# An expert layer's tile loop written out: 39 single tiles in place of ten turns of four

## The chip, the cores and the metric

The kernel runs on one core of a Trainium2 chip, as one launch. The metric is the device time of that launch in microseconds (us), the median of several runs. The core has five engines that run their own instruction streams beside each other: TensorE (PE; its weight loads are shown as PEld), VectorE (DVE), ScalarE (ACT), GpSimd (POOL) and SyncE (SP). They meet only at semaphores. Transfers are issued by SP or POOL and carried out by the core's 16 DMA engines.

## The reference, cut to what matters

The whole is a small language model: an embedding of 4 x 512 tokens to 256 features, a stick-breaking attention, a mixture of experts, a causal attention and two layers of windowed attention with a gated network. The change touches the mixture of experts alone:

```python
router_logits = einsum('td,de->te', x_flat, moe_router)        # 2048 tokens, 8 experts
topk_logits, topk_idx = top_k(router_logits, 2)
topk_weights = softmax(topk_logits)
# the 4096 (token, expert) pairs sorted by expert: x_sort, group_sizes
w13_out = ragged_dot(x_sort, moe_w13, group_sizes)             # 256 -> 2*512, the expert's own weights
gate, up = split(w13_out, [512])
hidden = silu(gate) * up
out_dispatch = ragged_dot(hidden, moe_w2, group_sizes)         # 512 -> 256
out_flat = zeros.at[token_ids_sort].add(out_dispatch * w_sort)
```

## The kernel before, in words

The program is four blocks, one after the other, with a meeting of all engines between them (lines 199, 411, 817 and 1292 open them): embedding, stick-breaking attention, experts, and all the remaining attention and feed-forward layers. Every block but the experts is written out in full, instruction by instruction; the experts block (function `experts`, from line 691) has the only loops that run on the chip.

At its start the experts block has SP raise 11 semaphores by one turn's worth (line 821), load the router's weights (line 822) and then all experts' weights (lines 824 and 825), which stay in the tile `big`. PE turns the normalized tokens and multiplies them by the router (lines 990 and 1002), DVE finds the two best experts of a token and gives each (token, expert) pair a slot in a list sorted by expert, in which each expert's part begins at a multiple of 128. POOL scatters the tokens to these slots of `moe_in` in HBM, 32 indirect transfers (line 848). With 4096 pairs and 8 experts the list needs at most (4096 + 8*127) // 128 = 39 tiles of 128 rows; `MOE_TILES` is rounded up to a multiple of `MOE_STEP` = 4, so it is 40. `moe_tile_e` holds the expert's number for each tile.

Then the tiles are worked off in ten turns of four tiles. Each engine runs its own loop (`Fori`, lines 827, 850, 930, 961, 1014). In a turn:

- SP loads four tiles (512 KB, line 829) into `moe_x_in` in one transfer, as soon as PE has turned the fourth tile of the turn before.
- PE, per tile: turns x (`turn_in`, 2 transposes, line 1019), multiplies by the gate half and the up half of the expert's first weights (`widen`, line 1025, 4 matmul records each), turns the hidden rows (`turn_hidden`, 4 transposes, line 1033) and multiplies by the second weights (`narrow`, line 1041, 8 records). The order is skewed by one tile: gate of tile u, turn_in of tile u+1, turn_hidden of tile u-1, up of tile u, load of the next expert's number into a register (`load_expert`, line 1047), narrow of tile u-1. The skew lives within a turn: it starts anew with `load_expert(0)` and `turn_in(0)` and ends with `turn_hidden(3)` and `narrow(3)`, and the next turn's first `turn_in` stands behind that `narrow`.
- ACT copies the turned x out of PSUM (line 965), takes silu of the gate (line 976) and copies the turned hidden rows (line 970). DVE multiplies silu(gate) by up (line 935) and copies the result to `moe_y_out` (line 941).
- POOL stores four tiles (512 KB, line 852) to `moe_out` in HBM once all four are there.

Waits inside the loops compare a semaphore with a register (the class `Signal` works out the value from the turn's number); that is what the 11 raised semaphores are for. The block ends when POOL has seen all stores land (line 853) and every engine has executed a DRAIN and met the others. The next block begins with POOL gathering the rows of `moe_out` by slot (line 1370), DVE adding them to the stream (line 1403), then normalizing.

Of the kernel before, what the change touches and what calls it, by code (L numbers as in the profile page):

```python
# [32 lines left out]
MOE_STEP = 4  # L33
MOE_TILES = -(-MOE_TILES // MOE_STEP) * MOE_STEP
# [7 lines left out]


class Signal:

    def __init__(self, ctx, nc, name, per):
        self.sem = ctx.enter_context(nc.semaphore(name))  # L50
        self.per = per
        self.passed = 0

    def at(self, i, n):
        assert -self.per < n <= self.per, (n, self.per)
        return i * self.per + ((self.passed + 1) * self.per + n)
# [654 lines left out]
def experts(nc, bank, share, slot, ident, xT, xn_all, router_w, big, xs, ys, router, w13, w2, next_loads, loaded_ca):  # L711
# [5 lines left out]

    K = MOE_STEP
    STEPS = MOE_TILES // K
# [6 lines left out]
    with ExitStack() as ctx:  # L726
        def st(name, shape, dt=F32):
            return ctx.enter_context(nc.sbuf_tensor(f"moe_{name}", shape, dt))

        def signal(name, per):  # L730
            return Signal(ctx, nc, f"moe_{name}", per)
# [45 lines left out]

        x_loaded = signal("x_loaded", 16)
        x_ps = signal("x_ps", K)
        x_done = signal("x", K)  # L780
        gate_ps = signal("gate_ps", K)
        up_ps = signal("up_ps", K)
        gated = signal("gated", K)
        hid = signal("hid", K)
        hidT_ps = signal("hidT_ps", K)
        hidT_done = signal("hidT", K)
        down_ps = signal("down_ps", K)
        y_done = signal("y", K)
        stored = sem("stored")
        every = [x_loaded, x_ps, x_done, gate_ps, up_ps, gated, hid, hidT_ps, hidT_done, down_ps, y_done]  # L790
# [26 lines left out]
        with nc.Block() as block:  # L817
            @block.sync
            def _(sp):
                for s in every:  # L820
                    sp.sem_inc(s.sem, s.per)
                sp.dma_start(router_w[:, :, :], router.rearrange("(c p) n -> p c n", p=P)).then_inc(loaded_router, 16)
                for e in range(MOE_E):
                    sp.dma_start(W13[:, e], w13[e].rearrange("(c p) n -> p c n", p=P)).then_inc(loaded_w, 16)
                    sp.dma_start(W2[:, e], w2[e].rearrange("(c p) n -> p c n", p=P)).then_inc(loaded_w, 16)
                sp.wait_ge(scattered, 16 * 2 * NT)
                with sp.Fori(0, STEPS) as j:
                    sp.wait_ge(x_ps.sem, x_ps.at(j, 0))
                    sp.dma_start(x_in[:, :, :], xs_tiles[:, bass.ds(K * j, K), :]).then_inc(x_loaded.sem, 16)
                for dst, src in next_loads:  # L830
                    sp.dma_start(dst, src if len(src.shape) == 2 and src.shape[0] == P
                                 else src.rearrange("(c p) n -> p c n", p=P)).then_inc(loaded_ca, 16)

            @block.gpsimd
            def _(pool):
# [14 lines left out]
                with pool.Fori(0, STEPS) as j:  # L850
                    pool.wait_ge(y_done.sem, y_done.at(j, K))
                    pool.dma_start(ys_tiles[:, bass.ds(K * j, K), :], y_out[:, :, :]).then_inc(stored, 16)
                pool.wait_ge(stored, 16 * STEPS)

            @block.vector
            def _(dve):
# [73 lines left out]
                with dve.Fori(0, STEPS) as j:  # L930
                    def hide(u):
                        dve.wait_ge(gated.sem, gated.at(j, u + 1))
                        dve.wait_ge(up_ps.sem, up_ps.at(j, u + 1))
                        dve.wait_ge(hidT_ps.sem, hidT_ps.at(j, u + 1 - 2))
                        dve.tensor_tensor(hidden[u % 2][:], ps_up[u % 2][:], act_gate[u % 2][:],  # L935
                                          ALU.mult).then_inc(hid.sem, 1)

                    def copy_y(u):
                        dve.wait_ge(down_ps.sem, down_ps.at(j, u + 1))
                        dve.wait_ge(stored, j * 16)  # L940
                        dve.tensor_copy(y_out[:, u, :], ps_y[u % 2][:, 0:D]).then_inc(y_done.sem, 1)

                    for u in range(K):
                        hide(u)
                        if u >= 1:
                            copy_y(u - 1)
                    copy_y(K - 1)

            @block.scalar
            def _(act):  # L950
# [10 lines left out]
                with act.Fori(0, STEPS) as j:  # L961
                    def copy_x(u):
                        act.wait_ge(x_ps.sem, x_ps.at(j, u + 1))
                        act.wait_ge(up_ps.sem, up_ps.at(j, u + 1 - 2))
                        act.activation(x_inT[u % 2][:], ps_xT[:, 0:D], ACT.Copy).then_inc(x_done.sem, 1)  # L965

                    def copy_hidden(u):
                        act.wait_ge(hidT_ps.sem, hidT_ps.at(j, u + 1))
                        act.wait_ge(down_ps.sem, down_ps.at(j, u + 1 - 2))
                        act.activation(hiddenT[u % 2][:], ps_hT[:], ACT.Copy).then_inc(hidT_done.sem, 1)  # L970

                    copy_x(0)
                    for u in range(K):
                        act.wait_ge(gate_ps.sem, gate_ps.at(j, u + 1))
                        act.wait_ge(hid.sem, hid.at(j, u + 1 - 2))
                        act.activation(act_gate[u % 2][:], ps_gate[u % 2][:], ACT.Silu).then_inc(gated.sem, 1)  # L976
                        if u + 1 < K:
                            copy_x(u + 1)
                        if u >= 1:
                            copy_hidden(u - 1)  # L980
                    copy_hidden(K - 1)

            @block.tensor
            def _(pe):
# [29 lines left out]
                with pe.Fori(0, STEPS) as j:  # L1014
                    def turn_in(u):
                        pe.wait_ge(x_loaded.sem, x_loaded.at(j, 16))
                        pe.wait_ge(x_done.sem, x_done.at(j, u))
                        for c in range(C):
                            last = pe.transpose(ps_xT[:, c * P:(c + 1) * P], x_in[:, u, c * P:(c + 1) * P], ident[:])
                        last.then_inc(x_ps.sem, 1)  # L1020

                    def widen(u, part, ps, done):
                        for c in range(C):
                            w = W13[:, bass.ds(expert[u], 1), c, part * MOE_F:(part + 1) * MOE_F]
                            last = pe.matmul(ps[u % 2][:], x_inT[u % 2][:, c * P:(c + 1) * P],  # L1025
                                             w.rearrange("p e f -> p (e f)"), start=(c == 0), stop=(c == C - 1))
                        last.then_inc(done.sem, 1)

                    def turn_hidden(u):
                        pe.wait_ge(hid.sem, hid.at(j, u + 1))  # L1030
                        pe.wait_ge(hidT_done.sem, hidT_done.at(j, u))
                        for c in range(FCH):
                            last = pe.transpose(ps_hT[:, c * P:(c + 1) * P], hidden[u % 2][:, c * P:(c + 1) * P],
                                                ident[:])
                        last.then_inc(hidT_ps.sem, 1)

                    def narrow(u):
                        pe.wait_ge(hidT_done.sem, hidT_done.at(j, u + 1))
                        pe.wait_ge(y_done.sem, y_done.at(j, u + 1 - 2))
                        for c in range(FCH):  # L1040
                            last = pe.matmul(ps_y[u % 2][:, 0:D], hiddenT[u % 2][:, c * P:(c + 1) * P],
                                             W2[:, bass.ds(expert[u], 1), c, :].rearrange("p e f -> p (e f)"),
                                             start=(c == 0), stop=(c == FCH - 1))
                        last.then_inc(down_ps.sem, 1)

                    def load_expert(u):
                        expert.append(pe.value_load(tile_e[0:1, bass.ds(K * j + u, 1)], min_val=0, max_val=MOE_E - 1))

                    expert = []
                    load_expert(0)  # L1050
                    turn_in(0)
                    for u in range(K):
                        pe.wait_ge(x_done.sem, x_done.at(j, u + 1))
                        pe.wait_ge(gated.sem, gated.at(j, u + 1 - 2))
                        widen(u, 0, ps_gate, gate_ps)
                        if u + 1 < K:
                            turn_in(u + 1)
                        if u >= 1:
                            turn_hidden(u - 1)
                        pe.wait_ge(hid.sem, hid.at(j, u + 1 - 2))  # L1060
                        widen(u, 1, ps_up, up_ps)
# [993 lines left out]
```

## Time and profile before

| | |
|---|---|
| time, median of 3 runs | 1801.87 us (1801.68 to 1802.32) |
| the profiled execution: its own time | 1800.87 us |
| the profiled execution: span from first to last instruction | 1799.3 us |
| PE busy, of the span | 1546.2 us (86%) |
| mean granted clock of PE | 0.949 |
| experts block | about 393 to 737 us of the span |
| of it the loop, first to last PE instruction | 472.30 to 728.90 us |

Times in rows are us from the span's start unless marked ns. In a timeline a row has start, duration, engine, line of the kernel, operation, output<-input, how many were merged, and in square brackets how long the engine had been idle and what ended that. "issue" there means that the engine waited for nothing the profile shows. A trailing q (PEldq, POOLq, SPq) marks what the engine's sequencer itself executes. The granted clock is a share of 2.4 GHz. The first table of rows has a stretch of the attention block, then turns two to ten of the experts' loop.

### The profile page before, as it was taken

The numbers are of one execution on the slowest core, as the hardware profiler recorded it, in microseconds if no ns is written. First come the engines' busy times: TensorE is split into PE (matmuls) and PEld (weight loads), VectorE is DVE, ScalarE is ACT, GpSimd is POOL, SyncE is SP. The second block draws the span as 40 slices with busy tenths as digits, with TensorE's granted clock in tenths as the row PEclk, the third lists the DMA queues.
The fourth block names the chain that finished last, engine by engine and source line by source line (L and its number), as shares of the span: only waits on it lengthen the run. The fifth ranks groups of instructions, "written<-read, shape, count | busy, mean of one in ns | idle before, by whom it ended". The sixth has DMA issues, their size and how long they took to land.

```text
span 1799.3 us, 26916 instructions
## 1 busy us (share of the span) xinstructions
PE 1546.2 (86%) x9156; PEld 962.8 (54%) x9157; DVE 929.6 (52%) x2545; ACT 848.7 (47%) x2043; POOL 416.8 (23%) x287
## 2 busy tenths in 40 slices
PE   3799999872499999398988697899999999999997
PEld 3456565552255555145555464556565656565664
DVE  2367777852011111255545566757575757566641
ACT  1477767640122222145555454564655555555542
POOL 4201230214200000430000133523333333342300
PEclk9899999985699999699999898999999999999998
DMA  5300000027111112224000000000000000000000
GB/s 97 118 1 1 1 2 1 1 74 259 65 35 47 35 47 82 62 62 154 13 13 1 12 29 20 6 4 4 4 4 4 15 4 4 15 16 16 27 9 21
DMA packets 43354, 62.32 MB, mean 35 GB/s; under 512 B 5406, under 2 KB 34532, under 8 KB 43236
## 3 DMA queue, kind: packets, MB, share of 16 engines
q1 hardware_dynamic: 37956, 45.05, 7.5%
q0 software_dynamic: 5280, 15.73, 3.2%
q8 instruction: 69, 1.13, 0.3%
q14 instruction: 49, 0.40, 0.1%
HBM read 39.81 MB, written 18.87 MB: 33 GB/s over the span
## 4 chain that ended last, share of the span: by engine, by line
PE 38%; DVE 9%; ACT 5%; issue 5%; POOL 2%; DMA 0%; ACTq 0%; DVEq 0%; POOLq 0%
PE pair L1933 9%; PE pair L1901 6%; PE pair L1848 5%; PE pair L1817 4%; PE pair L1828 3%; PE pair L1916 3%; PE pair L1868 3%; PE pair L1941 3%; ACT local_prob L1621 2%; DVE local_prob L1455 2%; DVE xn L1513 2%; PE pair L1910 1%; DVE local_prob L1434 1%; ACT local_probT L1630 1%; DVE sb_w L1472 1%
## 5 line engine op out<-in xcount | busy, mean ns | idle before, releaser
L482 DVE TENSOR_TENSOR_SCAN sb_prod<-big,scan_floor 128x128 f32<-128x128 f32 (+3 forms) x256 | 202.4, 855 | 82.2 <-PE pair L620 58.2
L1621 ACT ACTIVATE local_prob<-local_prob,local_neg_max 128x256 f32<-128x256 f32 (+3 forms) x384 | 190.2, 498 | 48.4 <-DVE local_neg_max L1434 48.0
L1630 ACT ACTIVATE local_probT<-pair 128x512 f32<-128x512 f32 x192 | 111.5, 590 | 212.7 <-PE pair L1828 212.1
L1347 POOL TENSOR_TENSOR local_rnorm<-local_norm_sq,half 128x16 f32<-128x16 f32 x32 | 93.0, 2905 | 460.5 <-DVE local_norm_sq L1486 460.5
L1933 PE MATMUL pair<-local_probT,big 128*128 128x512 f32 (+1 forms) x352 | 160.4, 606 | 2.9 <-ACT local_probT L1708 2.9
L1025 PE MATMUL pair<-big,moe_x_inT 128*128 x320 | 152.6, 605 | 7.3 <-ACT moe_x_inT L965 7.3
L935 DVE TENSOR_TENSOR moe_hidden<-pair,moe_act_gate 128x512 f32<-128x512 f32 x40 | 27.7, 692 | 199.9 <-PE pair L1025 199.9
L1828 PE MATMUL pair<-ident,local_prob 128*128 128x128 f32 x768 | 119.2, 282 | 12.2 <-DVE local_prob L1450 4.5
L1828 PEld LDWEIGHTS pair<-ident,local_prob 128*128 128x128 f32 x768 | 86.2, 141 | 79.2 <-issue 58.9
L1848 PE MATMUL pair<-local_probT,big 128*64 128x128 f32 x1440 | 103.8, 284 | 27.4 <-ACT local_probT L1630 27.4
L1848 PEld LDWEIGHTS pair<-local_probT,big 128*64 128x64 f32 x1440 | 79.1, 139 | 82.0 <-issue 45.8
L1455 DVE TENSOR_TENSOR local_prob<-local_prob,local_inv 128x512 f32<-128x512 f32 (+1 forms) x128 | 118.2, 924 | 4.4
L554 ACT ACTIVATE sb_prodT<-pair 128x512 f32<-128x512 f32 x160 | 89.0, 599 | 55.6 <-PE pair L620 55.5
L1434 DVE CUSTOM_DVE_ANT_0 local_prob<-pair,window_mask 128x256 f32<-128x256 f32 (+1 forms) x256 | 84.3, 385 | 55.6 <-PE pair L1817 55.6
L1933 PEld LDWEIGHTS pair<-local_probT,big 128*128 128x128 f32 (+1 forms) x352 | 65.3, 192 | 86.4 <-issue 73.6
L620 PE MATMUL pair<-ident,sb_prod 128*128 128x128 f32 x640 | 92.4, 283 | 13.3 <-ACT sb_prodT L554 11.8
L1901 PE MATMUL pair<-big,xT 128*128 128x512 f32 x192 | 93.3, 609 | 9.9 <-ACT local_xT_odd L1677 9.9
L544 ACT ACTIVATE big<-pair 128x128 f32<-128x128 f32 (+3 forms) x256 | 91.5, 448 | 13.4 <-PE pair L606 11.7
L1941 PE MATMUL pair<-big,local_hidden 128*128 128x256 f32 (+1 forms) x384 | 95.2, 390 | 1.0 <-DVE local_hidden L1540 1.0
L976 ACT ACTIVATE moe_act_gate<-pair 128x512 f32<-128x512 f32 x40 | 23.9, 597 | 142.4 <-PE pair L1025 142.4
L1901 PE MATMUL pair<-big,local_xT_odd 128*128 128x512 f32 x192 | 90.3, 593 | 0.0
L1817 PE MATMUL pair<-big 64*128 64x256 f32 (+3 forms) x640 | 88.1, 394 | 0.0
(228 smaller groups left out, 2757.8 us busy)
## 6 DMA issues: line engine op xcount, KB each, us to landing
big<-w SPq DMA_DIRECT2D x8, 1024.0 KB, 14.1
moe_in<-sb_zero SPq DMA_DIRECT2D x1, 5120.0 KB, 16.5
moe_x_in<-moe_in SPq DMA_DIRECT2D x10, 512.0 KB, 3.8
moe_out<-moe_y_out POOLq DMA_DIRECT2D x10, 512.0 KB, 3.3
big<-w SPq DMA_DIRECT2D x8, 512.0 KB, 12.3
big<-wqkv SPq DMA_DIRECT2D x2, 1536.0 KB, 6.2
big<-w SPq DMA_DIRECT2D x4, 640.0 KB
moe_in<-h SPq DMA_DIRECT2D x4, 512.0 KB, 2.9
```

Of the source, the lines that this page charges most:

```text
L482: dve.tensor_tensor_scan(prod[s % 2][:, qd, 0:w][:, ::-1], keep[s % 2][:, qd, 0:w][:, ::-1], scan_floor[:, N - w:N][:, ::-1], 0.0, ALU.mul ...
L1025: last = pe.matmul(ps[u % 2][:], x_inT[u % 2][:, c * P:(c + 1) * P], w.rearrange("p e f -> p (e f)"), start=(c == 0), stop=(c == C - 1))
L1434: last = dve.tensor_tensor_reduce(prob(a)[:, hd, 0:m * P], pairs[k][:, hd % 2, 0:m * P], mask, -1.0, -MASKED, ALU.add, ALU.min, accum_out= ...
L1455: dve.tensor_tensor(p, p, inv[:, a % 2, mine].unsqueeze(2).to_broadcast([P, 2, width]), ALU.mult).then_inc(scaled, 1)
L1621: last = act.activation(own, own, ACT.Exp, bias=neg_max[:, a % 2, hd:hd + 1], scale=-1.0, accum_out=sums[:, a % 2, hd:hd + 1])
L1630: act.activation(probT[:, k, :], RING[SLOT["t", no] % 3], ACT.Copy).then_inc(turned_sb, 1)
L1817: last = pe.matmul(pairs[k][:, i, 0:width], q_rows[rows, ch, t * P:(t + 1) * P], k_rows[rows, ch, first:first + width], start=True, stop=True)
L1828: last = pe.transpose(ps[:, i * P:(i + 1) * P], prob(a)[:, hd, c * P:(c + 1) * P], ident[:])
L1848: last = pe.matmul(bank[4][i * CA_D:(i + 1) * CA_D, ch * P:(ch + 1) * P], values[key][:, hd * CA_D:(hd + 1) * CA_D], probT[:, block // 4, ...
L1901: last = pe.matmul(ps, xTs[n // T % 2][:, c, at:at + P], w["wqkv"][:, n // NT, c, k * INNER:(k + 1) * INNER], start=(c == 0), stop=(c == C ...
L1933: last = pe.matmul(ps[0:wide, :], w["w1"][:, j // B, c, at:at + wide], nT[:, c, :], start=(c == 0), stop=(c == C - 1))
L1941: last = pe.matmul(ps[:, 0:D], hidden[0:rows, f, t * P:(t + 1) * P], w["w2"][0:rows, j // B, f, :], start=(f == 0), stop=(f == FC - 1))
```

## The change

`MOE_TILES` is no longer rounded up: 39 tiles. The `Fori` loops, the `Signal` class and the 11 raised semaphores are gone; each engine's stream holds all 39 tiles in a row, with waits against constants. The skew of PE's order now runs through all tiles: the gate of tile j, turn_in of tile j+1, turn_hidden of j-1, up of j, narrow of j-1, the next expert's number, for every j. `moe_x_in` and `moe_y_out` keep their four places, but each place is loaded and stored by its own transfer of 128 KB with its own semaphore: 39 loads and 39 stores in place of 10 and 10. The load of tile j waits for turn_in of tile j-4, the copy of tile j to `moe_y_out` waits for the store of tile j-4. The first expert's number is now read behind `turn_in(0)`, not ahead of it, and the number of tile j+1 behind `narrow(j-1)`, not ahead of it.

```diff
-MOE_STEP = 4
-MOE_TILES = -(-MOE_TILES // MOE_STEP) * MOE_STEP
+MOE_RING = 4
...
             def _(sp):
-                for s in every:
-                    sp.sem_inc(s.sem, s.per)
                 sp.dma_start(router_w[:, :, :], router.rearrange("(c p) n -> p c n", p=P)).then_inc(loaded_router, 16)
...
-                with sp.Fori(0, STEPS) as j:
-                    sp.wait_ge(x_ps.sem, x_ps.at(j, 0))
-                    sp.dma_start(x_in[:, :, :], xs_tiles[:, bass.ds(K * j, K), :]).then_inc(x_loaded.sem, 16)
+                for j in range(MOE_TILES):
+                    if j >= K:
+                        sp.wait_ge(x_ps, j - K + 1)
+                    sp.dma_start(x_in[:, j % K, :], xs_tiles[:, j, :]).then_inc(x_loaded[j % K], 16)
...
-                with pool.Fori(0, STEPS) as j:
-                    pool.wait_ge(y_done.sem, y_done.at(j, K))
-                    pool.dma_start(ys_tiles[:, bass.ds(K * j, K), :], y_out[:, :, :]).then_inc(stored, 16)
-                pool.wait_ge(stored, 16 * STEPS)
+                for j in range(MOE_TILES):
+                    pool.wait_ge(y_done, j + 1)
+                    pool.dma_start(ys_tiles[:, j, :], y_out[:, j % K, :]).then_inc(stored[j % K], 16)
+                for k in range(K):
+                    pool.wait_ge(stored[k], 16 * len(range(k, MOE_TILES, K)))
...
+                turn_in(0)
+                last_expert, expert = None, expert_of(0)
+                for j in range(MOE_TILES):
+                    pe.wait_ge(x_done, j + 1)
+                    if j >= 2:
+                        pe.wait_ge(gated, j - 1)
+                    widen(j, expert, 0, ps_gate, gate_ps)
+                    if j + 1 < MOE_TILES:
+                        turn_in(j + 1)
+                    if j >= 1:
+                        turn_hidden(j - 1)
+                        pe.wait_ge(hid, j)
+                    widen(j, expert, 1, ps_up, up_ps)
+                    if j >= 1:
+                        narrow(j - 1, last_expert)
+                    last_expert = expert
+                    if j + 1 < MOE_TILES:
+                        expert = expert_of(j + 1)
+                turn_hidden(MOE_TILES - 1)
+                narrow(MOE_TILES - 1, last_expert)
```

The streams of ACT and DVE are written out in the same way, each in the order that it had within a turn, with `j` in place of `u`.

## Rows read from the trace of the kernel before

**Rows 1.** Stretch, us, busy (records) of PE, PEld, DVE, ACT, POOL; clock, DMA share, GB/s

```profile
200.00:245.00 45.00, 42.19 (x450) 27.33 (x452) 31.37 (x38) 34.03 (x73) 2.54 (x2) 1.00 0.01 2
...
526.00:728.00 202.00, 189.85 (x703) 115.45 (x702) 35.73 (x64) 45.28 (x96) 6.07 (x8) 1.00 0.15 49
```

**Rows 2.** Waits of the experts block: who waited, for whom, us, times, longest

```profile
PE pair L1041 <- ACT moe_hiddenT L970: 7.9, 10, 0.8
PE pair L1025 <- ACT moe_x_inT L965: 7.3, 10, 0.7
```

**Rows 3.** Timeline of PE and POOL in the loop: start, duration, line, operation, idle before

```profile
472.30 0.68 PE L1019 MATMUL pair<-ident,moe_x_in 128*128 128x128 f32 x2 [50.38 <-DMA moe_x_in<-moe_in]
...
499.07 1.99 PE L1041 MATMUL pair<-big,moe_hiddenT 128*128 x8 [0.79 <-ACT moe_hiddenT L970]
500.90 0.40 PE L1019 MATMUL pair<-ident,moe_x_in 128*128 128x128 f32 x2
502.03 1.98 PE L1025 MATMUL pair<-big,moe_x_inT 128*128 x4 [0.74 <-ACT moe_x_inT L965]
...
507.50 0.38 PE L1019 MATMUL pair<-ident,moe_x_in 128*128 128x128 f32 x2
...
511.60 1.88 PE L1025 MATMUL pair<-big,moe_x_inT 128*128 x4
...
513.32 0.38 PE L1019 MATMUL pair<-ident,moe_x_in 128*128 128x128 f32 x2
...
703.42 0.38 PE L1019 MATMUL pair<-ident,moe_x_in 128*128 128x128 f32 x2
...
730.02 0.75 POOL L852 DMA_DIRECT2D moe_out<-moe_y_out  x1 [24.56 <-DVE moe_y_out L941]
```

**Rows 4.** Lines 1041 (508 to 514 us) and 1047 on PE's sequencer: ns min/median/max, starts

```profile
L1041 PEldq FUSED_REGOPS  x4: 46/46/60, 509.1 to 509.5; - x4
...
L1047 PEldq TENSOR_LOAD <-moe_tile_e x40: 297/302/662, 430.3 to 713.8; - x40
```

**Rows 5.** DMA issues of the page: count, KB each, median us to landing

```profile
moe_x_in<-moe_in SPq DMA_DIRECT2D x10, 512.0 KB, 3.8
moe_out<-moe_y_out POOLq DMA_DIRECT2D x10, 512.0 KB, 3.3
...
moe_in<-ca_all,moe_slot POOLq DMA_INDIRECT x32, 2.4
...
big<-moe_out,moe_slot POOLq DMA_INDIRECT x32, 2.8
...
gathered<-emb,row_i POOLq DMA_INDIRECT x16, 6.2
...
router_w<-router SPq DMA_DIRECT2D x1, 8.0 KB, 2.2
```

**Rows 6.** Line 821 on SP's sequencer: the raised semaphores, ns and starts

```profile
L821 SPq EVENT_SEMAPHORE  x11: 17/17/17, 393.4 to 394.0; - x11
```

**Rows 7.** Timeline of PE in the routing: the wait for the router's weights

```profile
396.25 1.97 PE L990 MATMUL pair<-ident,ca_all 128*128 128x128 f32 x8 [0.89 <-DMA router_w<-router]
```

**Rows 8.** POOL's DRAIN at the end of each of the four blocks: ns, start

```profile
L199 POOLq DRAIN  x1: 2442/2442/2442, 56.7 to 56.7; - x1
...
L411 POOLq DRAIN  x1: 1136/1136/1136, 390.6 to 390.6; - x1
...
L817 POOLq DRAIN  x1: 3504/3504/3504, 733.6 to 733.6; - x1
...
L1292 POOLq DRAIN  x1: 5077/5077/5077, 1759.3 to 1759.3; - x1
```

**Rows 9.** Timeline of POOL: the last operation ahead of three of these DRAINs

```profile
56.77 1.01 POOL L163 TENSOR_TENSOR sb_norm_scale<-sb_norm_square,half 128x4 f32<-128x4 f32 x1 [7.25 <-DVE sb_norm_square L149]
...
390.64 1.03 POOL L455 TENSOR_TENSOR sb_rstd<-sb_var_eps,half 128x4 f32<-128x4 f32 x1 [4.72 <-DVE sb_var_eps L512]
...
1759.36 2.35 POOL L1366 TENSOR_TENSOR h<-h,local_prob 128x1024 f32<-128x1024 f32 x1 [1.23 <-DVE xn L1513]
```

More of the change, by code:

```diff
@@ L41 @@
 FW = [128, 128, 128, 128, 128, 42]
[L44 to L56, printed above, removed]
 def program(nc, ids, emb, proj, sb_wq, sb_wk, sb_wv, sb_wv2, sb_wo2, kinds, router, w13, w2, ca_wq, ca_wk, ca_wv, ca_wo,
@@ L728, in st @@
             return ctx.enter_context(nc.sbuf_tensor(f"moe_{name}", shape, dt))
-        def signal(name, per):
-            return Signal(ctx, nc, f"moe_{name}", per)
         def sem(name):
@@ L776, in experts @@
         scattered = sem("scattered")
[L778 to L790, printed above, removed]
+        x_loaded, stored = [sem(f"x_loaded{k}") for k in range(K)], [sem(f"stored{k}") for k in range(K)]
+        x_ps, x_done, gate_ps, up_ps, gated, hid = (sem(x) for x in ("x_ps", "x", "gate_ps", "up_ps", "gated", "hid"))
+        hidT_ps, hidT_done, down_ps, y_done = (sem(x) for x in ("hidT_ps", "hidT", "down_ps", "y"))
         ps_y, ps_gate, ps_up, ps_hT, ps_xT = bank[0:2], bank[2:4], bank[4:6], bank[6], bank[7]
@@ L928, in _, with hide, copy_y @@
                 dve.tensor_copy(tile_e[:], tile_f[:]).then_inc(route, 1)
[L930 to L947, printed above, removed]
+                def hide(j):
+                    dve.wait_ge(gated, j + 1)
+                    dve.wait_ge(up_ps, j + 1)
+                    if j >= 2:
+                        dve.wait_ge(hidT_ps, j - 1)
+                    dve.tensor_tensor(hidden[j % 2][:], ps_up[j % 2][:], act_gate[j % 2][:], ALU.mult).then_inc(hid, 1)
+                def copy_y(j):
+                    dve.wait_ge(down_ps, j + 1)
+                    if j >= K:
+                        dve.wait_ge(stored[j % K], 16 * (j // K))
+                    dve.tensor_copy(y_out[:, j % K, :], ps_y[j % 2][:, 0:D]).then_inc(y_done, 1)
+                for j in range(MOE_TILES + 1):
+                    if j < MOE_TILES:
+                        hide(j)
+                    if j >= 1:
+                        copy_y(j - 1)
             @block.scalar
@@ L1013, in _ @@
                 pe.wait_ge(route, R_TILE_E)
[L1014 to L1061, printed above, removed]
-                        if u + 1 < K:
-                            load_expert(u + 1)
-                        if u >= 1:
-                            narrow(u - 1)
-                    turn_hidden(K - 1)
-                    narrow(K - 1)
@@ new lines, in turn_in, with widen @@
+                def turn_in(j):
+                    pe.wait_ge(x_loaded[j % K], 16 * (j // K + 1))
+                    if j >= 1:
+                        pe.wait_ge(x_done, j)
+                    for c in range(C):
+                        last = pe.transpose(ps_xT[:, c * P:(c + 1) * P], x_in[:, j % K, c * P:(c + 1) * P], ident[:])
+                    last.then_inc(x_ps, 1)
+                def widen(j, expert, part, ps, done):
+                    for c in range(C):
+                        w = W13[:, bass.ds(expert, 1), c, part * MOE_F:(part + 1) * MOE_F]
+                        last = pe.matmul(ps[j % 2][:], x_inT[j % 2][:, c * P:(c + 1) * P],
+                                         w.rearrange("p e f -> p (e f)"), start=(c == 0), stop=(c == C - 1))
+                    last.then_inc(done, 1)
@@ new lines, in turn_hidden, with narrow @@
+                def turn_hidden(j):
+                    pe.wait_ge(hid, j + 1)
+                    if j >= 1:
+                        pe.wait_ge(hidT_done, j)
+                    for c in range(FCH):
+                        last = pe.transpose(ps_hT[:, c * P:(c + 1) * P], hidden[j % 2][:, c * P:(c + 1) * P], ident[:])
+                    last.then_inc(hidT_ps, 1)
+                def narrow(j, expert):
+                    pe.wait_ge(hidT_done, j + 1)
+                    if j >= 2:
+                        pe.wait_ge(y_done, j - 1)
+                    for c in range(FCH):
+                        last = pe.matmul(ps_y[j % 2][:, 0:D], hiddenT[j % 2][:, c * P:(c + 1) * P],
+                                         W2[:, bass.ds(expert, 1), c, :].rearrange("p e f -> p (e f)"),
+                                         start=(c == 0), stop=(c == FCH - 1))
+                    last.then_inc(down_ps, 1)
```

47 lines of the change are left out of this document (26 added, 21 removed).

## The prediction

> **What bounds the kernel now.** All of the change lies in one block, so from the page I went to that block: the busy time by stretch, the waits, the timeline around one turn's end, the DMA issues, and at last the meeting that closes the block.
>
> In the loop PE is the bound and nearly full. From 526 to 728 us it is busy for 189.85 of 202 us at a granted clock of 1.00, the 2.4 GHz level; DVE (35.73) and ACT (45.28) are far from it, and the DMA engines are used for 0.15 of the time [rows 1]. The reader should look for the 12 us that PE lacks. The waits name them: PE stood still ten times ahead of `narrow` for ACT's copy of the turned hidden rows (7.9 us in all) and ten times ahead of `widen` for ACT's copy of the turned x (7.3 us) [rows 2]. Ten is the number of turns: the stalls are at the turns' edges, none is inside. The timeline shows one edge: the last `narrow` of turn one waits 0.79 us, the next turn's `turn_in(0)` starts at 500.90, and its gate matmul waits 0.74 us [rows 3]. Inside a turn the skew puts another tile's matmuls over each of these copies; at an edge there is none.
>
> Two pitches give the size of an edge. Inside a turn, one `turn_in` starts at 507.50 and the next at 513.32: a tile costs 5.82 us. From turn to turn `turn_in(0)` goes from 500.90 to 703.42 in eight turns: 25.315 us each. Four tiles are 23.28, so an edge costs 2.035 us (0.79 + 0.74 idle, and 0.5 of matmuls that don't overlap at the refill) [rows 3].
>
> **The change part by part.**
>
> *Turns' edges.* Of ten turns nine edges go; the first start and the last finish stay, as in turn one and turn ten. What is late next? Tile 4's `turn_in` now lies behind tile 3's gate like any inner one, and ACT, DVE and PE have the same order and the same two buffers as inside a turn, so the pitch there, 5.82, is the measured answer for every j. 9 x 2.035 = 18.3 us. Lower end: none of it, if something keeps the pitch at 25.3 for four tiles; upper end: the 18.3, since an inner tile is already PE without a wait, so no more can be had.
>
> *One tile fewer.* The fortieth tile is an inner tile's worth of PE: 5.8 us. Since PE is the bound it is all on the path. The zeroing of `moe_in`, 39/40 of before, ends long before anybody reads it: nothing.
>
> *Loads.* The first load of 512 KB takes 3.8 us to land and PE waits for it at 472.30 [rows 3, 5]. Now it waits for 128 KB. Nearest rows: 8 KB by SP in 2.2, 512 KB in 3.8. On a line between them 128 KB gives 2.6; gain 1.2 us, bounds 0 (the three loads behind it slow it as if it were one) and 1.6. The other 38 are hidden: a place is refilled from the moment that `turn_in(j-4)` is over, some 23 us (four tiles) ahead of its need, and SP has nothing else queued but the next block's weights, which before and after are issued with more than 20 us to spare. If that cover were gone, a tile would pay at most a landing, 2 to 4 us.
>
> *Stores.* POOL issues one per tile for 0.75 us each, which before it did once a turn; it does nothing else there, and a place is rewritten 23 us after. What counts is the last: issued at 730.02, it lands in 3.3 us for 512 KB, and the block's end waits for that [rows 3, 5]. For 128 KB the nearest row is POOL's scatter of one tile to HBM, 2.4 us. Gain 0.9, bounds 0 and 1.1 (the 2.2 of the 8 KB).
>
> By the Trainium skill, page "DMA: Bandwidth & Descriptors", section "Anatomy of one DMA — SWDGE (gpsimd) path", such a transfer costs about 2.0 us plus its bytes at 436 GB/s. That would be 3.2 us for 512 KB, and the trace agrees with 3.3; for 128 KB it is an estimate of 2.3, and the sum would be 0.1 us better by it.
>
> *The DRAIN that ends the block.* This part I would have missed in a view of busy time. POOL's DRAIN begins at 733.6, when the last store has landed, takes 3.504 us, and all engines wait for it. In the other blocks a DRAIN outlasts POOL's last operation by: 0.08 in the second (390.6 + 1.136 against 390.64 + 1.03), some 1.37 in the first (56.7 + 2.442 against 57.78) and 2.67 in the last (1759.3 + 5.077 against 1761.71) [rows 8, 9]. POOL issued 0, 16 and 32 transfers in them, and here 32 + 10 = 42 [rows 5]. 16, 32 and 42 times 0.082 us are 1.3, 2.6 and 3.4: the DRAIN grows by 0.082 us per transfer that POOL issued in the block. After the change there are 32 + 39 = 71, and it takes 5.9: a loss of 2.4 us, all on the path. Bounds: 0 (if not the transfers but something else sets it) and 2.4.
>
> *Raised semaphores.* Eleven of them start from 393.4 to 394.0 ahead of the router's load [rows 6], and PE waits 0.89 us for that load [rows 7]. Without them it is issued 0.6 earlier; the wait has room for it, and from there the routing is a chain of PE, ACT and DVE up to the scatter. Gain 0.6, bounds 0 and 0.6.
>
> *Register work.* The loops' additions, the moves ahead of transfers and the branches lie on sequencers that run ahead; at the first load and the last store a few tenths may show. I count nothing; the bounds are 0 and 0.6.
>
> *The expert's number.* It is read once per tile as before, 0.3 us on PE's sequencer, 0.66 at the longest [rows 4]. That of tile 0 now stands behind `turn_in(0)`, where PE waits for ACT for over a microsecond anyway (500.90 to 502.03 in turn two [rows 3]). That of tile j+1 moves behind `narrow(j-1)`, right ahead of the gate that uses it; queued behind it on PE's sequencer are that gate's eight instructions and all that follows. In an inner tile the sequencer has done `narrow`'s register work by 509.5, while the gate starts on PE at 511.60 only [rows 3, 4]: 2.1 us of cover for 0.3 to 0.66. Nothing; per tile 0 to 0.66 if the cover is gone, which is rival B.
>
> *Sum.* 18.3 + 5.8 + 1.2 + 0.9 + 0.6 - 2.4 = 24.4 us. The profiled execution took 1800.87 (1.6 more than its span) and would take 1776.5. The median of the runs is 1.0 above it, so 1777.5; with the uncounted tenths I say 1777. What follows the block (gather, the remaining layers) starts earlier and is otherwise the same, since it starts from a meeting of all engines.
>
> **The rivals.**
>
> *A. The edges stay in another form.* A queue or a copy that now falls behind tile after tile would give the 18.3 back over the row. Against it: the inner pitch is measured through three tiles, and neither ACT nor DVE has more than a third of the time in use [rows 1]. Without the edges: 24.4 - 18.3 = 6.1, so 1796.
>
> *B. The expert's number comes onto the path.* If PE's sequencer is not ahead at each tile, each pays the load and its register work, 0.3 to 0.66 us, 39 times: 12 to 26 us, and the time is 1789 to 1803; I take its middle and upper part as "no change". For it: the read has moved next to its use. Against it: the 2.1 us by which the sequencer is ahead there [rows 3, 4].
>
> *C. The written-out code has to be fetched (the other sign).* A loop runs its own few hundred instructions again; a row of 39 tiles is new code all the way, on five engines. If PE waited once per tile for code, at the price of a small load (2.2 us [rows 5]), 39 x 2.2 = 86 less 24 is 62 slower: 1864. It turns into a loss from 24.4/39 = 0.63 us per tile on. Against it: the attention stage, written out in full, runs 450 + 452 PE records in 45 us with PE busy for 42.19, 20 per us; experts code is 703 + 702 in 202 us, 7 per us [rows 1]. Code has come three times as fast as is needed here.
>
> The Trainium skill, page "Runtime: NRT & Kernel Launch", section "Instruction fetch mechanics", says that code streams in blocks of 16 KiB, mostly hidden, and that it is a taken branch out of the window that stalls. That would make C as good as impossible; the sum is without it either way.
>
> *D. The change does not do what it says:* a ring that in truth waits for the newest transfer. Every tile would then pay a landing, like C, and I count it with C.
>
> **How the numbers follow.** Forecast (1777): 0.85. A (1796): 0.05. B (1789 to 1803): 0.05. C and D (above 1803): 0.05. The forecast's own bounds: the best is 18.3 + 5.8 + 1.6 + 1.1 + 0.6 + 0.6 with no longer DRAIN, 28.0, which is 1773.9; the worst leaves out load, store, router (2.7) and pays the late number (0.7), 21.0, which is 1780.9. An edge mis-sized by a tenth is 2 us more, and runs vary by 0.5. I give 1772 to 1784, which holds nearly all of the forecast and leaves out A, B and C.
>
> About 0.2%, 3.6 us, is what a measurement of this kernel can tell from no change. Faster by more: the forecast, A and the lower half of B, 0.92. Within: the upper part of B, 0.03. Slower: C and D, 0.05.
>
> **What would show it.** In the profile after: `turn_in` at a pitch of 5.82 us through all 39 tiles and PE's waits for ACT once each instead of ten times; loop from first to last PE instruction 256.6 - 18.3 - 5.8 = 232.5 us; first x load landing in about 2.6 and last store in 2.4; router's wait 0.3 in place of 0.89; POOL's DRAIN at the block's end 5.9 us. If the DRAIN is still 3.5, my line through four points is an accident. Wrong altogether: a PE gap in every tile (B), or gaps marked "issue" at regular distances with no releaser (C).

## The result and the profile after

The changed kernel takes 1782.51 us, median of 4 runs (1781.89 to 1786.87), beside 1801.93 for the kernel before (4 runs); the ratio is 0.9897, 95% interval 0.988 to 0.9914. The forecast was 1777, range 1772 to 1784. So the sign is right and the time lies in the range, at its upper end: 5.5 us of the expected 25 are missing. With the runs of later sessions taken in, the kernel before has 1803.3 us (median of 45 runs, 1800.9 to 1807.7) and the changed one 1782.0 (8 runs, 1777.1 to 1786.9), a gain of 21.3 us; in the session in which the changed kernel was run a second time the ratio was 0.9865 (0.9841 to 0.989).

First, where the time stands, block by block. The two tables are the busy time by stretch; the stretches are the four blocks, cut where all engines meet. The columns are as in [rows 1]. The kernel before:

```profile
0.00:60.30 60.30, 29.71 (x144) 24.52 (x145) 23.56 (x116) 15.88 (x50) 20.80 (x33) 1.00 0.38 73
60.30:393.30 333.00, 295.19 (x2784) 183.16 (x2784) 233.66 (x342) 222.42 (x497) 64.10 (x49) 0.97 0.05 17
393.30:737.20 343.90, 263.34 (x980) 167.27 (x980) 55.19 (x152) 62.67 (x131) 39.65 (x49) 0.87 0.25 86
737.20:1799.30 1062.10, 958.02 (x5248) 587.82 (x5248) 617.21 (x1935) 547.75 (x1365) 292.26 (x156) 0.97 0.07 22
```

The changed kernel:

```profile
0.00:59.50 59.50, 28.74 (x144) 23.84 (x144) 23.28 (x116) 15.83 (x50) 20.80 (x33) 1.00 0.39 73
59.50:394.60 335.10, 298.43 (x2784) 185.16 (x2784) 233.83 (x342) 222.66 (x497) 64.17 (x49) 0.96 0.05 17
394.60:712.10 317.50, 252.67 (x958) 164.62 (x958) 53.89 (x150) 59.37 (x128) 53.15 (x78) 0.86 0.27 92
712.10:1780.40 1068.30, 965.44 (x5248) 591.37 (x5248) 617.46 (x1935) 547.92 (x1365) 292.52 (x156) 0.96 0.07 21
```

The experts block, the only one that the change touches, is 26.4 us shorter, 2.0 more than forecast. But block two is 2.1 longer and the last block 6.2 longer, with the same instructions: the counts in brackets are equal, PE's busy time is not (958.02 and 965.44), and the granted clock is a hundredth lower in both. In all 0.8 + 26.4 - 2.1 - 6.2 = 18.9 us of span.

Now the experts block. PE's waits (who, for whom, us, times, longest), where [rows 2] had ten of each:

```profile
PE pair L1016 <- ACT moe_hiddenT L942: 0.8, 1, 0.8
PE pair L999 <- ACT moe_x_inT L936: 0.6, 1, 0.6
```

Its timeline, with the lines that answer to [rows 3] (lines 993, 999, 1016 and 821 are the old 1019, 1025, 1041 and 852):

```profile
470.47 0.66 PE L993 MATMUL pair<-ident,moe_x_in 128*128 128x128 f32 x2 [48.30 <-DMA moe_x_in<-moe_in]
...
480.22 0.38 PE L993 MATMUL pair<-ident,moe_x_in 128*128 128x128 f32 x2
...
689.65 0.38 PE L993 MATMUL pair<-ident,moe_x_in 128*128 128x128 f32 x2
...
700.74 1.99 PE L1016 MATMUL pair<-big,moe_hiddenT 128*128 x8 [0.79 <-ACT moe_hiddenT L942]
702.76 0.42 DVE L911 COPY moe_y_out<-pair 128x256 f32<-128x256 f32 x1 [2.79 <-PE pair L1016]
703.48 0.54 POOL L821 DMA_DIRECT2D moe_out<-moe_y_out  x1 [2.67 <-DVE moe_y_out L911]
```

By these rows `turn_in` of tile 2 starts at 480.22 and that of tile 38 at 689.65: 36 pitches of 5.818 us, the 5.82 of an inner tile, through the whole row. The loop runs from 470.47 to 702.73, 232.3 us; forecast 232.5. The transfers (KB each, median us to landing) and POOL's DRAIN at the block's end (ns, start), against [rows 5, 8]:

```profile
moe_x_in<-moe_in SPq DMA_DIRECT2D x39, 128.0 KB, 2.0
moe_out<-moe_y_out POOLq DMA_DIRECT2D x39, 128.0 KB, 2.0
...
L787 POOLq DRAIN  x1: 5860/5860/5860, 706.1 to 706.1; - x1
```

### The profile page after: what moved, and what is told of

Read it like the earlier page. It is cut to its first block, busy times and chain, and to the rows that moved or that the text cites. A ratio compares the mean times of both kernels' runs of the same rounds, so it can differ in the third digit from the quotient of the medians.

```text
span 1780.4 us, 26520 instructions
## 1 busy us (share of the span) xinstructions
PE 1545.3 (87%) x9134; PEld 965.0 (54%) x9134; DVE 928.5 (52%) x2543; ACT 845.8 (48%) x2040; POOL 430.7 (24%) x316
## 4 chain that ended last, share of the span: by engine, by line
PE 39%; DVE 10%; ACT 5%; issue 5%; POOL 2%; DMA 0%; ACTq 0%; DVEq 0%; POOLq 0%
PE pair L1909 9%; PE pair L1877 6%; PE pair L1824 5%; PE pair L1793 4%; PE pair L1804 3%; PE pair L1844 3%; PE pair L1892 3%; ACT local_prob L1597 3%; PE pair L1917 3%; DVE local_prob L1431 2%; DVE xn L1489 2%; PE pair L1886 1%; DVE local_prob L1410 1%; DVE sb_w L1448 1%; PE pair L1850 1%
## 5 line engine op out<-in xcount | busy, mean ns | idle before, releaser
L949 ACT ACTIVATE moe_act_gate<-pair 128x512 f32<-128x512 f32 x39 | 23.4, 599 | 172.9 <-PE pair L999 172.9
```

## The experiments

Two questions were open. What made the gain of the block: the skew across the edges, or the loop's own machinery (its branches and its waits against registers)? And where did the missing 5.5 us go: is it the clock, or does the change slow the blocks behind it?

**e1_edges: the edges put back into the written-out row.** PE's part of the edit; ACT and DVE get the order that goes with it.

```diff
                 for j in range(MOE_TILES):
+                    if first_of_turn(j):          # j % 4 == 0
+                        turn_in(j)
...
-                    if j + 1 < MOE_TILES:
+                    if not last_of_turn(j):       # j % 4 == 3 or the last tile
                         turn_in(j + 1)
...
-                    if j >= 1:
+                    if not first_of_turn(j):
                         narrow(j - 1, last_expert)
+                    if last_of_turn(j):
+                        turn_hidden(j)
+                        narrow(j, expert)
```

> The changed kernel, written out and with 39 tiles as it is, but with the edges of the turns put back: after every fourth tile PE finishes turn_hidden and narrow before the next turn_in, and ACT and DVE keep the order that goes with it. Theory 1 (the skew across the edges is what paid): nine edges at 2.035 us come back, the loop from first to last PE instruction goes from 232.3 to 250.6 us, PE waits for ACT ten times at each of the two copies, and the time is 18.3 above the changed kernel, 1800.8. Rival (the loop's branch and register waits were the cost of an edge, the skew hardly counts): the loop stays within 3 us of 232.3. Either way the DRAIN that ends the block stays at 5.86 us.

Measured: 1793.49 us (4 runs, 1792.06 to 1797.94), ratio to before 0.9945 (0.9924 to 0.9967). PE's waits and, from its timeline, the first matmul of two turns eight turns apart:

```profile
PE pair L1026 <- ACT moe_hiddenT L950: 7.9, 10, 0.8
PE pair L1009 <- ACT moe_x_inT L944: 5.6, 10, 0.6
```

```profile
494.79 0.38 PE L1003 MATMUL pair<-ident,moe_x_in 128*128 128x128 f32 x2
...
695.93 0.38 PE L1003 MATMUL pair<-ident,moe_x_in 128*128 128x128 f32 x2
```

A turn takes (695.93 - 494.79) / 8 = 25.14 us, an edge 25.14 - 4 x 5.818 = 1.87 (0.79 + 0.56 idle, and 0.52 of matmuls that don't overlap). In the kernel before a turn took 25.315. So of the 2.04 us of an edge 1.87 come with the order of the work alone. The other 0.17 go with the shorter wait for ACT's copy of x, 0.56 in place of 0.74. That register waits and the loop's arithmetic make this difference is argued, not shown: the two kernels also differ in the size of the loads and in where the expert's number is read. The loop came out at 248.4 us, 16.1 above the changed kernel, where 18.3 were expected. Theory 1 holds in kind; the split was not foreseen, nor was the time, 7 us under the 1800.8. By the two profiles 1.5 of them are the nine smaller edges, 0.7 the loop's head, where less was run at the lower clock level, 2.2 the routing ahead of the loop (granted clock 0.69 between 393 and 402 us, 0.50 in the changed kernel's profile; the loop began 73.7 us into the block, not 75.9), and 1.9 lie in the other three blocks. The last 1 is that the medians are nearer to each other than the two profiled runs.

**e2_sp_stores: the stores issued by SP.**

```diff
-                for j in range(MOE_TILES):                                    # POOL
-                    pool.wait_ge(y_done, j + 1)
-                    pool.dma_start(ys_tiles[:, j, :], y_out[:, j % K, :]).then_inc(stored[j % K], 16)
...
+                for j in range(MOE_TILES + K + 1):                            # SP
...                                                                            # load of tile j, as before
+                    if j > K:
+                        i = j - K - 1
+                        sp.wait_ge(y_done, i + 1)
+                        sp.dma_start(ys_tiles[:, i, :], y_out[:, i % K, :]).then_inc(stored[i % K], 16)
...                                                                            # the waits for the last stores, now on SP
```

> The changed kernel with the 39 stores issued by SP, between its loads, instead of by POOL. POOL then has only its 32 scatters in the block. Theory 1 (the DRAIN costs 0.082 us per transfer that POOL issued, and can begin when POOL has nothing more to do): its DRAIN takes 2.7 us and begins right after the scatters at about 468 us, hidden by the loop; the block then ends when SP has seen the last store land, so 5.9 us go from the path, give or take 0.5 for the store itself, and the block is 311.5 us long in place of 317.5. Rival (the DRAIN waits for landings or has a fixed price at the end of a block): the end of the block stays where it was, within 1 us. What the whole time does depends on the clock in the other blocks: 1776.6 with the changed kernel's clock, some us either way.

Measured: 1774.08 us (4 runs, 1768.77 to 1774.8), ratio to before 0.9825 (0.9803 to 0.9847). The block's length, its DRAIN and its end:

```profile
393.50:705.00 311.50, 251.96 (x958) 164.31 (x958) 54.07 (x150) 59.37 (x128) 32.01 (x39) 0.87 0.28 94
```

```profile
L787 POOLq DRAIN  x1: 17944/17944/17944, 452.2 to 452.2; - x1
```

```profile
702.32 0.42 DVE L914 COPY moe_y_out<-pair 128x256 f32<-128x256 f32 x1 [2.79 <-PE pair L1019]
702.77 0.32 SPq L807 DMA_DIRECT2D moe_out<-moe_y_out  x1
705.02 1.28 ACT L1709 ACT_TABLE_LOAD   x1 [4.89 <-PEq L787]
```

311.50 us, to the tenth what theory 1 gave, but to the tenth by luck. From PE's last matmul to the meeting it is 2.7 us in place of 9.4, 6.7 less where 5.9 were expected, and the loop was 0.9 shorter (231.4); on the other side, the loop began 77.4 us into the block and not 75.9, as PE waited 1.40 us for the router's weights. The theory itself, that the DRAIN leaves the path, is shown by its row. POOL's sequencer comes to the DRAIN at 452.2 while its scatters are still queued; it ends at 470.1, 2.8 us behind the last scatter's 467.3, and 235 us before anybody waits for it. What is left at the end is the last store, 702.77 to 704.9.

**e3_half_stores: twice as many stores, the same bytes.**

```diff
-                    pool.dma_start(ys_tiles[:, j, :], y_out[:, j % K, :]).then_inc(stored[j % K], 16)
+                    for n in range(2):
+                        half_row = slice(n * D // 2, (n + 1) * D // 2)
+                        pool.dma_start(ys_tiles[:, j, half_row], y_out[:, j % K, half_row]).then_inc(stored[j % K], 16)
...                                                                            # the waits for `stored` count 32 in place of 16
```

> The changed kernel with each tile stored in two transfers of 64 KB, 78 in place of 39, all by POOL. Theory 1 (0.0816 us per transfer and 0.07 fixed): POOL issues 32 + 78 = 110 transfers in the block, and its DRAIN takes 9.0 us, 3.2 more than with 71; the block ends 3.2 to 4 us later. Rival by bytes or by what the last transfer moves: the bytes are the same, the last transfer is half as large, so the DRAIN stays at 5.9 or shortens. PE's loop stays at 232.3 us by both.

Measured: 1784.76 us (4 runs, 1784.14 to 1786.19), ratio 0.9892 (0.9875 to 0.9908).

```profile
L787 POOLq DRAIN  x1: 9045/9045/9045, 707.5 to 707.5; - x1
```

Forecast 9.0, measured 9.045, with 110 transfers; the block took 321.5 us, 4.0 more than the changed kernel's 317.5, and the loop 231.6. The price per transfer is shown by now at 0, 16, 32, 42, 71 and 110 of them, and here the number of transfers grew with the bytes unchanged.

**before_late4 and before_late2: the kernel before, its last block started later.**

```diff
                 pool.wait_ge(stored, 16 * STEPS)
+                for scratch in (act_gate + hidden)[0:4]:       # [0:2] in before_late2
+                    pool.memset(scratch[:], 0.0)
```

> The kernel before with four memsets on POOL (0.46 us each, 1.9 in all) behind its last wait in the experts block, so that the last block starts some 1.9 us later or less, with nothing else changed. Theory 1 (the 6 us that the last block lost in the changed kernel are stretches at the lower clock level that depend on when the block starts): the last block, 1062.1 us in the kernel before, comes out longer by some us, up to 1070, with more time at a granted clock of 0.5, and the time moves by clearly more than 1.9 or scatters from run to run. Rival (the written-out code or the different transfers made the last block slower): the last block stays 1062.1 within 0.5 and the time is 1803.8.

> The kernel before with two memsets on POOL (0.46 us each) behind its last wait in the experts block, the last block 0.9 us later. The memsets alone cost 0.9 us. Theory 1: block three 344.8, the last block anywhere from 1062 to 1068, its surplus over 1062 standing in stretches at a granted clock of 0.5. Rival: last block 1062 to 1063, as in the kernel before and with four memsets.

Measured: before_late4 1803.87 us (10 runs, 1801.81 to 1805.23), ratio 1.0001 (0.9991 to 1.0011); before_late2 1809.68 (10 runs, 1802.2 to 1811.31), ratio 1.003 (1.002 to 1.0039). The last block took 1063.1 us in the one profile and 1062.6 in the other, so taken by the profiles both speak for the rival (the first a little less, as it allowed 0.5 above 1062.1). But the times of before_late2 don't fit it: 1.9 us of added work moved the median by 0.8 (the kernel before had 1803.05 beside it), and 0.9 us of added work moved it by 6.2, with nine of ten runs between 1807.7 and 1811.3. These nine have a mean granted clock of 0.942 to 0.946; the one that was profiled is the tenth, 1802.2 at 0.949. So a shift of a microsecond, without any written-out code, can make the long runs the usual ones. Where their surplus lies no profile shows.

**before_again and after_again: both kernels, unchanged, profiled once more.**

> The kernel before, unchanged, profiled once more. The time beside the four kernels just run went from 1800.9 to 1807.2 in 13 runs, where the first four were within 0.6. Theory 1 (the clock): blocks one and three take what they took, 60.3 and 343.9 us within 1; if this profile is one of the longer runs, the whole surplus is in blocks two and four, there in stretches with a granted clock of 0.5, and the last block is longer than 1062 by as much. Rival (the last block is 1062 us in the kernel before whatever the run, and 1067 to 1068 only behind written-out code): the last block is 1062 to 1063 again, also in a long run.

> The changed kernel, unchanged, profiled once more. Theory 1: block three is 317.5 us within 1.5 (its start varies with the router's load and the clock there), the loop 232.3 within 0.5, the DRAIN 5.86; blocks two and four differ from the first profile (335.1 and 1068.3) by up to some us, as the clock falls. Rival (the last block is fixed by the code): 1068.3 within 0.5 again.

Measured: before_again 1802.98 us (10 runs, 1801.13 to 1807.5), after_again 1781.23 (4 runs, 1777.07 to 1783.11). In after_again the experts block took 318.4 us and the DRAIN 5.860, as expected, the loop 231.6, 0.7 below its figure where 0.5 was allowed, block two 334.6 and the last block 1067.5. That is 0.8 from the first profile's 1068.3, so the changed kernel was seen twice with a long last block and this run does not speak against the rival. The other one does. Busy time by block, two to four, of the kernel before in this run:

```profile
59.50:394.60 335.10, 298.38 (x2784) 185.09 (x2784) 233.79 (x342) 222.52 (x497) 64.13 (x49) 0.96 0.05 17
394.60:736.90 342.30, 261.74 (x980) 166.66 (x980) 55.20 (x152) 62.66 (x131) 39.67 (x49) 0.87 0.25 86
736.90:1804.20 1067.30, 964.63 (x5248) 591.29 (x5248) 617.33 (x1935) 547.80 (x1365) 291.93 (x156) 0.96 0.07 21
```

The kernel before, not a line changed, has a block two of 335.1 us and a last block of 1067.3, as the changed kernel has, against 333.0 and 1062.1 in its first profile. (The experts block was expected within 1 of 343.9 and took 342.3.) So the rival in its strict form, that these 6 us come only behind written-out code, is out. That they come more often behind it is not. Some of them are seen in one stretch of the last block, 67.9 to 177.9 us behind its start, in the kernel before's first profile and in this one:

```profile
805.10:915.10 110.00, 94.87 (x621) 59.35 (x620) 61.97 (x232) 61.64 (x165) 3.02 (x3) 1.00 0.22 76
```

```profile
804.80:914.80 110.00, 97.43 (x625) 60.79 (x624) 63.06 (x233) 59.55 (x160) 3.02 (x3) 0.98 0.22 76
```

The granted clock is 1.00 in the one and 0.98 in the other: for parts of the stretch PE was at the 1.2 GHz level. Over the whole last block the traces record 86 to 90 us at that level in the six profiles that took 1067.2 to 1068.3 us (this one and five of written-out kernels), and 71 to 75 in the four of 1062.1 to 1063.3 (three of the kernel before and its variants, and e2_again below). Set against this run, the first profile of the changed kernel has 342.3 - 317.5 = 24.8 us less in its block and 23.8 less of span; with both profiles of each kernel the block's gain lies between 23.9 and 26.4.

**e5_warm and e6_warm: PE kept busy where it waits.** They start from e2_sp_stores; the transposes compute nothing that is used.

```diff
+                for _ in range(262):                           # 340 in e6_warm
+                    pe.transpose(ps_xT[:, 0:P], ident[:], ident[:])
                 turn_in(0)
...
+                for _ in range(140):                           # 164 in e6_warm
+                    pe.transpose(bank[7][:, 0:P], ident[:], ident[:])
                 pe.wait_ge(loaded_ca, 16 * 6)
```

> The kernel with the stores on SP, and PE given idle work: 262 transposes of the identity into an unused PSUM bank ahead of its loop in the experts block, where it waits for the scatters, and 140 at the start of the last block, where it waits for the first normalized tokens. They compute nothing that is used. Theory 1 (a good part of what blocks three and four take is PE at the lower clock level after an idle wait): the loop starts warm and takes 229.0 us instead of 232.3; the first products of the last block run at 0.43 us a record instead of 0.86 and the block is 8 to 14 us shorter than 1067; in all 1760 to 1766 instead of 1774. If the 262 transposes outlast the wait for the first load, up to 2 of it are lost. Rival (the granted clock does not follow PE's work): no gain, and the loop stays at 232.3.

> As e5_warm, with the idle transposes sized by its trace: 340 in place of 262, since the 262 took 30.1 us and ended 9.6 us ahead of the first load, and 164 in place of 140, since the 140 ended 2.7 us ahead of the first normalized tokens. Theory 1 (PE has to be busy right up to the work for it to run at the higher level): the granted clock stays 1.00 from about 436 us on, the first gate matmuls of the loop run at 0.43 us a record and the loop takes 229.0 us; the first products of the last block take 14 to 15 us in place of 17.1, and the time is 3 to 8 us below e2_again. Rival (the level falls whatever PE does in the wait): loop 232.3, products 17.1 and no difference to e5_warm.

> The kernel with the stores on SP, unchanged, once more beside e6_warm. Theory 1: block three 311.5 us within 1.5, loop 232.3, and the last block 1062 to 1068 as the clock falls; the time 1774 within 3.

Measured: e5_warm 1770.95 us (4 runs, 1769.29 to 1776.9), ratio to before 0.982 (0.9792 to 0.9848); e6_warm 1771.13 (5 runs, 1767.85 to 1772.76), ratio 0.9817 (0.9804 to 0.9831); e2_again beside it 1774.76 (6 runs, 1766.75 to 1776.24), ratio 0.984 (0.9826 to 0.9853). The run of e2_again that was profiled is its shortest, 8 us below the other five; its block three took 308.1 us, where 311.5 within 1.5 was expected, since the loop (231.9) began 74.0 us into it and not 77.4, and its last block 1063.3. PE's timeline of e5_warm:

```profile
430.35 30.14 PE L1028 MATMUL pair<-ident 128*128 128x128 f32 x262 [8.64 <-DMA big<-w]
470.08 0.69 PE L996 MATMUL pair<-ident,moe_x_in 128*128 128x128 f32 x2 [9.59 <-DMA moe_x_in<-moe_in]
471.32 3.78 PE L1002 MATMUL pair<-big,moe_x_inT 128*128 x4 [0.56 <-ACT moe_x_inT L939]
...
724.91 1.22 PE L1842 MATMUL pair<-ident,xn 128*128 128x128 f32 x8 [2.67 <-DVE xn L140]
727.26 17.08 PE L1849 MATMUL pair<-xT,ca_all 128*128 128x512 f32 x32 [1.13 <-ACT xT L1629]
```

And of e6_warm:

```profile
430.92 40.09 PE L1028 MATMUL pair<-ident 128*128 128x128 f32 x340 [7.59 <-DMA big<-w]
471.63 0.44 PE L996 MATMUL pair<-ident,moe_x_in 128*128 128x128 f32 x2 [0.63 <-DMA moe_x_in<-moe_in]
472.63 1.98 PE L1002 MATMUL pair<-big,moe_x_inT 128*128 x4 [0.56 <-ACT moe_x_inT L939]
...
723.20 1.22 PE L1842 MATMUL pair<-ident,xn 128*128 128x128 f32 x8 [0.33 <-DVE xn L140]
725.54 14.02 PE L1849 MATMUL pair<-xT,ca_all 128*128 128x512 f32 x32 [1.12 <-ACT xT L1629]
```

In e5_warm PE stood idle 9.59 us ahead of the loop, and its first four gate records took 3.78 us, as without the transposes. With 0.63 us of idle time they took 1.98, and the loop 229.0 us (471.63 to 700.61), the forecast. The 32 product records of the last block took 14.02 us in e6_warm, with 0.33 us of idle time ahead of the transposes that come before them; with 2.67 us there, in e5_warm, they took 17.08, no less than the 16.40 of e2_sp_stores without idle work. So PE's clock follows what PE did just before.

e5_warm missed its forecasts: the loop took 232.3 us and not 229.0, the last block was 2.5 us below 1067.2 and not 8 to 14, and the time is 1771 and not 1760 to 1766. For e6_warm the lower end of the forecast came true: 3.6 us below e2_again by the medians, with overlapping ranges, where 3 to 8 were expected. The loop accounts for 2.4 to 3.0 of them; a gain in the last block is not shown, since it took 1066.0 us in e6_warm and 1067.2 and 1063.3 in the two profiles of its parent.

Both e2_sp_stores and e6_warm beat the two kernels of this case.

## Why the prediction was right, and where it was off

*Turns' edges, 18.3 us, and one tile, 5.8.* Together 24.1 forecast, 256.6 - 232.3 = 24.3 measured (23.4 between the second profiles of the two kernels, 255.0 and 231.6). The mechanism was right; that 0.17 of an edge's 2.04 us do not come with the order showed only in e1_edges.

*Loads and stores.* The first load landed in 2.1 us (468.38 to 470.44), not 2.6, the last store in 2.0, not 2.4. The line between 8 KB and 512 KB was too steep at its lower end: 128 KB landed in no more than the 2.2 us of the 8 KB row. Both errors made the gain too small: from the block's start to the loop's first matmul it went from 79.0 to 75.9 us, 3.1 less where 1.8 (load and raised semaphores) were forecast, and 1.3 of the block's surplus of 2.0 stand there. The estimate of 2.3 us worked out from the Trainium skill ("DMA: Bandwidth & Descriptors", "Anatomy of one DMA — SWDGE (gpsimd) path") was nearer for the store than mine of 2.4, and still above the 2.0 measured.

*The DRAIN.* 5.9 forecast, 5.860 measured; e3_half_stores put the slope to the test at 110 transfers. This is the one term that worked against the change, and e2_sp_stores shows that the whole DRAIN can be taken off the path. The stretch from PE's last matmul to the meeting went from 8.3 to 9.4 us, +1.1, where +1.5 was forecast.

*Raised semaphores, 0.6.* In the first profile PE's wait for the router's weights was gone, where 0.3 had been forecast. But SP's code is the same there in all eight profiles of written-out kernels, and in four of them (e2_sp_stores, e3_half_stores, after_again, e6_warm) PE waited 1.14 to 1.40 us, as the 8 KB landed 3.1 to 3.3 us after their issue, in the other four 1.7 to 1.8. A term of 0.6 is below what this landing varies by; it is neither confirmed nor refuted.

*The step that was off* is the last of the sum: "What follows the block (gather, the remaining layers) starts earlier and is otherwise the same", and with it "runs vary by 0.5". The parts of the sum are right to 2 us in all, and what follows the block does have the same instructions; but 8 us came back in blocks two and four of the profiled run, as time at the lower clock level. The kernel before loses them too in other runs: its first four runs, 1801.7 to 1802.3, were from the better end of a spread that reaches 1807.7, so that "runs vary by 0.5" was read off too few of them. Against the median of its 45 runs, 1803.3, the sum of 24.4 gives 1778.9; measured is 1782.0.

The 3 us between are not accounted for term by term, but the runs say where to look. Of the 41 later runs of the kernel before, the ten longest (1805.4 to 1807.7 us) have a mean granted clock of 0.944 or 0.945 and the others 0.946 to 0.949. Of the changed kernel's eight, seven took 1781.0 to 1786.9 us at 0.941 to 0.944, and one 1777.07 at 0.946, where the forecast had put it. Of the eight profiles of written-out kernels five had 1067.2 to 1068.3 us in the last block and the others 1066.0, 1064.7 and 1063.3; of the four of the kernel before and its late variants three had 1062.1 to 1063.1 and one 1067.3. This fits a long last block being the usual one in the changed kernel and the rarer one in the kernel before. It is not shown, since of each set of runs only one was profiled; and it need not be the written-out code as such, as in before_late2 a mere shift of the start made long runs the usual ones. What sets how often PE's clock falls inside the last block is open. That the time still lies in the range is owed to the range's width, and a little to the block's own 2.0 us of surplus.

Rivals: none came true. A (edges in another form) and B (the expert's number) are refuted by the pitch of 5.818 us over 36 tiles, C (code fetch) and D (a ring that waits for the newest transfer) by the same, since no record of the row comes late.

## What to carry to other kernels

Software-pipelined work in a loop pays an edge per turn, and its size can be read off before anything is built: the pitch of turns less the pitches inside. Before moving transfers to POOL, or cutting them smaller there, look at the DRAIN ahead of the next meeting of the engines: POOL's grows with their number, while SP's took 0.007 us in e2_sp_stores, where SP had issued all 39 loads and 39 stores. And before a term of a few us is believed, compare the blocks that a change does not touch: if they differ between two profiles, the difference of the spans is not the change's.

## What the runs showed of the hardware

- POOL's DRAIN takes about 0.07 us plus 0.0816 us per transfer that POOL issued in the block: 1.36 us past the last operation at 16, 2.67 at 32, 3.50 at 42, 5.86 at 71, 9.05 at 110. It does not grow with the bytes (78 stores of 64 KB cost more than 39 of 128 KB), and runs beside other engines' work when it is reached early.
- A transfer of 128 KB to or from HBM lands in 2.0 to 2.2 us issued by SP as a load, 1.7 by SP as a store and 2.0 by POOL as a store; 64 KB by POOL takes 1.8.
- Two profiles of one unchanged kernel differ by 5.2 us in a block of 1062, at equal instructions, with the granted clock 0.97 and 0.96.
- After 9.59 us of idle time PE's first four gate records took 3.78 us, after 0.63 us of it 1.98.
- At an edge of a turn PE's wait for ACT's copy of x is 0.74 us in the loop form and 0.56 in the written-out form; inside a turn neither form has such a wait.
